# The selective scan of a two-slot network: its input product goes to a PSUM bank by halves of the channels, and the C rows come by broadcasting transfers from DRAM

**Profile.** The page is one execution under the profiler, slowest core; times in us unless marked ns, Lnnn a source line. Parts: engine busy times, 40 slices in busy tenths (PEclk is TensorE's granted clock), DMA queues, the critical chain, the costliest instruction groups (busy, mean ns, idle before and its releaser), DMA issues.

```text
span 7369.6 us, 61822 instructions
## 1 busy us (share of the span) xinstructions
PE 5443.8 (74%) x22604; PEld 2574.1 (35%) x22604; DVE 3998.2 (54%) x7759; ACT 2534.5 (34%) x3350; POOL 954.4 (13%) x437
## 2 busy tenths in 40 slices
PE   5665777877776777777777677787777867778857
PEld 2242243433324233433232424333423422433423
DVE  5646665536643765535763476553666366655133
ACT  2312523254331342245224143324433325232413
POOL 2202200002101220001200021010220022000000
PEclk8765977688877787688777788868887868777968
DMA  1000001000000000100000000020000000010010
GB/s 68 0 16 15 0 16 30 14 3 16 14 1 20 14 0 17 30 14 3 17 13 16 17 1 16 2 42 4 3 14 14 16 17 0 16 30 14 2 29 2
DMA packets 54780, 106.73 MB, mean 14 GB/s; under 512 B 8128, under 2 KB 43712, under 8 KB 47936
## 3 DMA queue, kind: packets, MB, share of 16 engines
q1 hardware_dynamic: 54464, 102.66, 6.3%
HBM read 74.18 MB, written 28.44 MB: 14 GB/s over the span
## 4 chain that ended last, share of the span: by engine, by line
PE 47%; DVE 24%; ACT 11%; issue 9%; DMA 4%; POOL 3%; SPq 1%; DVEq 0%; ACTq 0%; POOLq 0%; PEldq 0%
PE bank L1532 6%; PE bank L1542 6%; DVE arena L1319 5%; PE bank L1394 5%; ACT arena L1435 5%; PE bank L1306 4%; PE bank L668 4%; PE bank L1367 3%; PE bank L908 3%; DVE arena L701 2%; PE bank L918 2%; PE bank L1251 2%; DMA parts<-arena 2%; DVE arena L696 1%; DMA arena<-parts 1%
## 5 line engine op out<-in xcount | busy, mean ns | idle before, releaser
L1319 DVE TENSOR_REDUCE arena<-bank 128x1 f32<-128x512 f32 (+3 forms) x1536 | 850.1, 614 | 231.6 <-PE bank L1306 164.1
L1435 ACT ACTIVATE arena<-bank 128x1024 f32<-128x1024 f32 (+3 forms) x768 | 704.7, 918 | 732.7 <-PE bank L1367 468.0
L1306 PE MATMUL bank<-arena 48*128 48x512 bf16 (+3 forms) x1536 | 673.7, 506 | 264.8 <-DVE arena L1319 172.5
L707 POOL TENSOR_TENSOR arena<-arena 128x1024 f32<-128x1024 f32 x256 | 603.7, 2358 | 1581.5 <-DVE arena L701 1563.1
L1394 PE MATMUL bank<-arena 128*9 128x512 f32 (+3 forms) x3072 | 764.4, 578 | 10.7 <-ACT arena L1435 10.7
L701 DVE TENSOR_TENSOR_SCAN arena<-arena 128x1024 f32<-128x1024 f32 x256 | 691.5, 2701 | 62.0 <-ACT arena L681 54.6
L668 PE MATMUL bank<-arena,consts 128*128 128x512 f32 x1024 | 595.9, 714 | 39.9 <-POOL arena L707 39.7
L1532 PE MATMUL bank<-arena,weights 128*128 128x512 f32 x1024 | 549.5, 670 | 76.4 <-ACT arena L1551 76.4
L438 POOL TENSOR_TENSOR small<-small,mhalf 128x4 f32<-128x4 f32 x120 | 122.1, 1018 | 3684.6 <-DVE small L423 3684.2
L1542 PE MATMUL bank<-weights,arena 128*128 128x128 f32 x4096 | 509.9, 285 | 33.9 <-DVE arena L1563 33.8
L1542 PEld LDWEIGHTS bank<-weights,arena 128*128 128x128 f32 x4096 | 499.6, 201 | 91.6 <-issue 89.4
(11 more groups left out here) (279 smaller groups left out, 7199.3 us busy)
## 6 DMA issues: line engine op xcount, KB each, us to landing
parts<-arena SPq DMA_DIRECT2D x128, 192.0 KB, 2.9
arena<-parts SPq DMA_DIRECT2D x128, 192.0 KB
arena<-parts SPq DMA_DIRECT2D x128, 128.0 KB
weights<-in_wts SPq DMA_DIRECT2D x1, 9213.0 KB, 28.0
arena<-in_tables SPq DMA_DIRECT2D x32, 256.0 KB, 2.8
arena<-parts SPq DMA_DIRECT2D x128, 64.0 KB
X<-in_x SPq DMA_DIRECT2D x8, 256.0 KB, 3.0
out<-X SPq DMA_DIRECT2D x8, 256.0 KB, 2.3
```

The costliest lines, as they stand in the source:

```text
L707: g.tensor_tensor(BX(s, n), BX(s, n), CB(s, n).unsqueeze(1).to_broadcast([P, 2, T]), ALU.mult).then_inc(c.raises("state_c"), 1)
L1306: last = pe.matmul(bank(s, qt)[:, 0:n], stacks(s, QS)[r, h // 2, qt * P:(qt + 1) * P], stacks(s, KS)[r, h // 2, 0:n], start=True, stop=not ...
L1319: v.tensor_reduce(minus_max(s)[:, qt, h:h + 1], bank(s, qt)[:, 0:n], AXX, ALU.max, negate=True).then_inc(c.drains(qt), 1)
L1435: a.activation(pair_probs(s, kt, n), both_banks(s, 0, n), ACT.Exp, scale=SCORE_SCALE).then_inc(c.drains(1), 1)
```

**Starting point.**

- time, median of 3 runs: 7368.7 us (7368.11 to 7369.06)
- the profiled execution's own time: 7371.42 us
- its span in the profile: 7369.6 us
- mean granted TensorE clock: 0.788 of full speed
- PE, DVE, ACT, POOL busy: 74%, 54%, 34%, 13% of the span
- chain that ended last, by engine: PE 47%, DVE 24%, ACT 11%, issue 9%, DMA 4%, POOL 3%
- input product, L696, 128x1024: x256, mean 1205 ns
- two scans in a row in the first stretch start at: 225.76 and 230.34 us

**Computes.**

```python
def mamba_block(x, ...):                       # once forward, once on the reversed sequence
    ...
    dbl = xp @ W_xproj
    dt, Bm, Cm = (dbl[..., :R], dbl[..., R:R + N], dbl[..., R + N:])     # R = 64, N = 16
    delta = jax.nn.softplus(dt @ W_dt + b_dt)
    dA = jnp.exp(delta[..., None] * A)
    dBx = delta[..., None] * Bm[:, :, None, :] * xp[..., None]

    def step(h, inp):
        dAt, dBxt, ct = inp
        h = dAt * h + dBxt
        return (h, jnp.einsum('bdn,bn->bd', h, ct))
    _, ys = lax.scan(step, h0, (dA, dBx, Cm))   # over the tokens
    ...
```

**Patch.** The input product is written to bank 1, one half of the channels (512 columns) at a time, and the scan reads it there and writes the state to SBUF; so a state has two products and two scans on VectorE, where it had one of each. TensorE no longer broadcasts C, and ScalarE no longer copies it. ScalarE's copy of dt now takes all 96 rows of the projection, the rows of C among them; SyncE stores those 16 rows to DRAM once per direction, and for each state a transfer reads one row of 2 KB and writes it to all 128 partitions. There are three buffers for C, and a transfer waits until the state three before it has been multiplied by C. The arenas grow by 512 columns. The kinds of step (`scan0` to `scan2`, `scan_first0`, `scan_first1`) only name which buffer's semaphore is raised; the tables that map the kinds to functions and to lengths are left out of the diff here, with one entry of `SYNC` added for `c_rows_y` and `scan_y`.

```diff
@@ -88,6 +88,7 @@
 
 
 
+SCANS = ("scan_first0", "scan_first1", "scan0", "scan1", "scan2")
 NORM = {"var": 1, "rstd": 1, "normed": 1, "bank0": 1}
 RAISES = {
     "rest": {},
...
@@ -96,9 +97,9 @@
     "mamba_in": {"var": 1, "rstd": 1, "normed": 1, "bank0": 1, "bank1": 1},
     "mamba_dir": {"gate_tanh": 1, "conv": 1, "conv_tanh": 1, "conv_out": 1,
                   "bc_parts": 1, "minus_abs": 1, "exp_abs": 1, "one_plus": 1, "log": 1, "delta": 1,
-                  "bank0": 2, "bank1": 3, "bank2": 2, "bank3": 2},
-    "scan": {"decay_ready": 1, "state": 1, "state_c": 1, "summed": 1, "bank0": 1, "bank1": 1},
-    "scan_first": {"decay_ready": 1, "state": 1, "state_c": 1, "bank0": 1, "bank1": 1},
+                  "rows_out": 16, "bank0": 2, "bank1": 3, "bank2": 2, "bank3": 2},
+    **{f"scan{k}": {"decay_ready": 1, "state": 1, "state_c": 1, "summed": 1, f"c_row{k}": 16, "bank0": 1} for k in range(3)},
+    **{f"scan_first{k}": {"decay_ready": 1, "state": 1, "state_c": 1, f"c_row{k}": 16, "bank0": 1} for k in range(2)},
     "mamba_out": {"summed": 1, "gated": 1, "bank0": 1, "bank2": 1, "bank3": 1},
     "combine": {"mixed": 1, "bank0": 1, "bank1": 1, "bank2": 1},
     "moe0_in": {"exped": 1, "weighed": 1, "expert_var": 1, "expert_root": 1, "root_parts": 1,
...
@@ -147,7 +148,7 @@
 
     mamba = [("norm", 0), ("mamba_in", 0)]
     for d in range(2):
-        mamba += [("mamba_dir", d)] + [("scan_first" if n < 2 else "scan", (d, n)) for n in range(NS)] + [("mamba_out", d)]
+        mamba += [("mamba_dir", d)] + [(f"scan_first{n}" if n < 2 else f"scan{n % 3}", (d, n)) for n in range(NS)] + [("mamba_out", d)]
     mamba += [("combine", 0)]
     steps = [("load", 0)] + mamba
     experts0 = [("norm", 0), ("moe0_in", 0)]
...
@@ -327,7 +328,7 @@
         half_bg = sb("half_bg", [P, 1])
         mhalf64 = sb("mhalf64", [P, NT * H])
         mhalf = mhalf64[:, 0:NT * E]
-        ARENA = 11968
+        ARENA = 12480
         X = [sb(f"X{s}", [P, NT, P]) for s in range(SLOTS)]
         W = [sb(f"W{s}", [P, NT, P]) for s in range(SLOTS)]
         WT = [sb(f"WT{s}", [P, T]) for s in range(SLOTS)]
...
@@ -487,7 +488,8 @@
         XB, EA, W1P, LW = RING, RING + 1024, RING + 2048, RING + 3072
         DA = lambda s, n: halves(ar(s, RING + 1024 * (n % 2), 1024))
         BX = lambda s, n: halves(ar(s, RING + 2048 + 1024 * (n % 3), 1024))
-        CB = lambda s, n: ar(s, RING + 5120 + 512 * (n % 2), 512)
+        CB = lambda s, n: ar(s, RING + 5120 + 512 * (n % 3), 512)
+        c_dram = [dram(f"c_rows{s}", [NS, T], FP32) for s in range(SLOTS)]
         LAG = 2
         u2 = lambda s: ar(s, U2, T).rearrange("p (t d) -> p t d", t=NT)
         xl = lambda s, d: ar(s, XL + T * d, T)
...
@@ -545,7 +547,7 @@
 
             pe.wait_ge(c.drained(0), c.fill_before(0, 1))
             for h in range(2):
-                last = pe.matmul(bank(s, 0)[0:RK, :], w("W_x", (d * 2 + h) * 96, RK), ar(s, XC + h * T, T),
+                last = pe.matmul(bank(s, 0)[0:96, :], w("W_x", (d * 2 + h) * 96, 96), ar(s, XC + h * T, T),
                                  start=h == 0, stop=h == 1)
             last.then_inc(c.fills(0), 1)
 
...
@@ -587,7 +589,7 @@
             a.wait_ge(c.sem("conv"), c.nth("conv"))
             a.activation(ar(s, THC, 1024), ar(s, ACC, 1024), ACT.Tanh).then_inc(c.raises("conv_tanh"), 1)
             a.wait_ge(c.filled(0), c.fill(0, 1))
-            a.copy(ar(s, DTT, T)[0:RK, :], bank(s, 0)[0:RK, :]).then_inc(c.drains(0), 1)
+            a.copy(ar(s, DTT, T)[0:96, :], bank(s, 0)[0:96, :]).then_inc(c.drains(0), 1)
             for h in range(2):
                 a.wait_ge(c.filled(2 + h), c.fill(2 + h, 1))
                 a.activation(ar(s, XB + h * T, T), bank(s, 2 + h)[:, :], ACT.Identity,
...
@@ -651,10 +653,9 @@
             d, n = arg
             if n == 0:
                 pe.wait_ge(c.drained(1), c.fill_past(1))
-            for k in range(2):
-                pe.wait_ge(c.drained(k), c.fill_before(k))
-                pe.matmul(bank(s, k)[:, :], selb[0:96, k * NS + n:k * NS + n + 1].to_broadcast([96, P]),
-                                   bcp(s), start=True, stop=True).then_inc(c.fills(k), 1)
+            pe.wait_ge(c.drained(0), c.fill_before(0))
+            pe.matmul(bank(s, 0)[:, :], selb[0:96, n:n + 1].to_broadcast([96, P]),
+                      bcp(s), start=True, stop=True).then_inc(c.fills(0), 1)
             yield
             if n >= LAG:
                 sum_states(c, s, n - LAG, LAG)
...
@@ -681,29 +682,51 @@
                 last = a.activation(DA(s, n)[:, h, 1:T], ar(s, DELTA + h * T + 1, T - 1), ACT.Exp,
                                     scale=w("A", (d * 2 + h) * NS + n, 1))
             last.then_inc(c.raises("decay_ready"), 1)
-            a.wait_ge(c.filled(1), c.fill(1))
-            if n >= 2:
-                a.wait_ge(c.sem("state_c"), c.past("state_c", 1))
-            a.copy(CB(s, n), bank(s, 1)[:, :]).then_inc(c.drains(1), 1)
+
+        def c_rows_y(c, s, d):
+
+            yield
+            nc.sync.wait_ge(c.drained(0), c.fill(0, 1))
+            nc.sync.dma_start(c_dram[s], ar(s, DTT, T)[RK + NS:RK + 2 * NS, :]).then_inc(c.raises("rows_out", 16), 16)
+
+        def scan_y(c, s, arg):
+
+            d, n = arg
+            if n == 0:
+                nc.sync.wait_ge(c.sem("rows_out"), c.past("rows_out"))
+                nc.sync.wait_ge(c.filled(3), c.fill_past(3))
+                nc.sync.wait_ge(c.sem("conv_out"), c.past("conv_out"))
+            if n >= 3:
+                nc.sync.wait_ge(c.sem("state_c"), c.past("state_c", 2))
+            nc.sync.dma_start(CB(s, n), c_dram[s][n:n + 1, :].to_broadcast([P, T])).then_inc(c.raises(f"c_row{n % 3}", 16), 16)
 
         def scan_v(c, s, arg):
             d, n = arg
             if n == 0:
                 v.wait_ge(c.sem("delta"), c.past("delta"))
+                v.wait_ge(c.drained(1), c.fill_past(1))
+            else:
+                v.wait_ge(c.sem("state"), c.past("state"))
             v.wait_ge(c.filled(0), c.fill(0))
-            if n >= 3:
-                v.wait_ge(c.sem("summed"), c.past("summed", 0))
-            v.tensor_tensor(BX(s, n), halves(ar(s, DX, 1024)),
-                                    bank(s, 0)[:, :].unsqueeze(1).to_broadcast([P, 2, T]), ALU.mult).then_inc(c.drains(0), 1)
-            v.wait_ge(c.drained(0), c.fill(0))
-            v.wait_ge(c.sem("decay_ready"), c.nth("decay_ready"))
-            flat = ar(s, RING + 2048 + 1024 * (n % 3), 1024)
-            v.tensor_tensor_scan(flat, ar(s, RING + 1024 * (n % 2), 1024), flat, 0.0, ALU.mult, ALU.add).then_inc(c.raises("state"), 1)
+            for h in range(2):
+                ins = v.tensor_tensor(bank(s, 1)[:, :], ar(s, DX + h * T, T), bank(s, 0)[:, :], ALU.mult)
+                if h == 0:
+                    c.link(ins)
+                    v.wait_ge(c.sem("decay_ready"), c.nth("decay_ready"))
+                    if n >= 3:
+                        v.wait_ge(c.sem("summed"), c.past("summed", 0))
+                else:
+                    ins.then_inc(c.drains(0), 1)
+                    v.wait_ge(c.drained(0), c.fill(0))
+                ins = v.tensor_tensor_scan(BX(s, n)[:, h, :], DA(s, n)[:, h, :], bank(s, 1)[:, :], 0.0, ALU.mult, ALU.add)
+                if h == 0:
+                    c.link(ins)
+            ins.then_inc(c.raises("state"), 1)
 
         def scan_p(c, s, arg):
             d, n = arg
             g.wait_ge(c.sem("state"), c.nth("state"))
-            g.wait_ge(c.drained(1), c.fill(1))
+            g.wait_ge(c.sem(f"c_row{n % 3}"), c.nth(f"c_row{n % 3}", 16))
             g.tensor_tensor(BX(s, n), BX(s, n), CB(s, n).unsqueeze(1).to_broadcast([P, 2, T]), ALU.mult).then_inc(c.raises("state_c"), 1)
 
         def mamba_out_t(c, s, d):
...
@@ -1647,7 +1671,7 @@
                        "moe1_first": moe1_t, "moe1": moe1_t, "moe1_out": moe1_out_t})
         SCALAR.update({"lat_in": lat_in_s, "max_rows": max_rows_s,
                        "moe1_in": moe1_in_s, "moe1_first": moe1_s, "moe1": moe1_s})
-        SYNC = {"lat_in": lambda c, s, arg: tables_y(c, s, 2), "max_rows": max_rows_y, "stack": stack_y, "ret_in": lambda c, s, arg: tables_y(c, s, 0)}
+        SYNC = {"mamba_dir": c_rows_y, **scans(scan_y), "lat_in": lambda c, s, arg: tables_y(c, s, 2), "max_rows": max_rows_y, "stack": stack_y, "ret_in": lambda c, s, arg: tables_y(c, s, 0)}
         attend = {kind: attend_t for kind in ("attend_first", "attend_turn2", "attend_turn3", "attend")}
         TENSOR.update(attend)
         SCALAR.update({kind: attend_s for kind in attend})
```

More of the change, by code:

```diff
@@ L137 @@
 LENGTH = {
-    "load": 2, "norm": (2.5, 3), "mamba_in": (2.5, 4), "mamba_dir": (11, 9, 8), "scan_first": (1.5, 1.5), "scan": (1.5, 1.5), "mamba_out": (6, 3), "combine": (4, 4),
+    "load": 2, "norm": (2.5, 3), "mamba_in": (2.5, 4), "mamba_dir": (11, 9, 8), **{kind: (1.5, 1.5) for kind in SCANS}, "mamba_out": (6, 3), "combine": (4, 4),
```

(9 more changed lines are left out.)

**Effect.** Change in run time: +0.24%.

The changed kernel is slower: 7394.85 us against 7379.2 us, medians of 20 runs each (the kernel before was measured again beside it), and a ratio of 1.0024 with a 95% interval of 1.0016 to 1.0032. The prediction was 7305 us with a range of 7215 to 7400, and faster at 0.74.

The account below looks back on a forecast made before the run. VectorE alone was taken to bound the first 32 states, a changing bound among TensorE, ScalarE and VectorE the other 224. Gains of 21 and 45 us, together about 65 us, gave 7305 us, range 7215 to 7400.

Parts of the forecast that it names:

- The first stretch: First 32 states, VectorE alone setting the pace: a state goes from 4.58 to 3.9 us, 21 us back.
- Split and contention nearly cancel on VectorE: States outside the first stretch: mean scan of 2701 ns leaves about 2.6 us, so VectorE gains only in crowded moments.
- 0.2 us per state of relief, 45 us: 224 states: TensorE's dropped broadcast (0.35 us) and ScalarE's copy (0.58 us), of which 0.2 us per state counts, 45 us.
- The strongest way to the other side: SyncE's C rows behind the other slot's stacking arrive late: 128 us, giving about 7430 us; slower at 0.18.

**Why the prediction was wrong.**

**The main cause.** The prediction forecast 65 us of gain, and the changed kernel took 1.0024 of the time before, a loss of some 18 us by that ratio. The order of the four instructions on VectorE made the change slower. Product, scan, product, scan through one bank is a chain in which each waits for the one before. With both products made first and then both scans, and the C rows by transfers as in the change, the kernel ran at 0.9915 of the time before, some 80 us below the changed kernel (1.0024) by the difference of ratios. Putting back the two extra waits cost 42 us of that (0.9972), and putting back the shorter product ahead of the wait for the decay together with the late return of bank 0 cost the other 38 us (1.0024). It was not the splitting, not GpSimd's contention and not the transfers.

**The first stretch: right.** In the first stretch, where one slot runs alone and VectorE sets the pace, the prediction expected 21 us from a scan that no longer stands still beside GpSimd's multiply (4.58 less 3.9 us a state is 22 us for 32 states by its own numbers). A state there went from 4.58 to 3.96 us, and its two directions gave back 18.4 us between first and last multiply. The half scan took 1.22 us under GpSimd's multiply and without it, while the scan with both inputs in SBUF had taken 3.44 us beside it and 2.29 us alone.

That VectorE stands still while GpSimd runs, when both inputs of the scan lie in SBUF, the prediction read from one scan. The whole trace of the kernel before shows it: 135 scans with no multiply beside them take 2.29 us, and the 121 that start under one take longer by what is left of it, less 0.14 to 0.15 us (2.30 to 3.45 us; the scan at 225.76 lost 1.15 us where 1.29 us of the multiply were still to come). The input product, which reads a bank, keeps its time: 1.20 to 1.22 us in the 77 cases without a multiply beside it, 1.19 to 1.22 us in the 179 with one. In the first stretch the first product stands alone, and the second has all but its first 0.16 us under the multiply of the earlier trace rows (224.69):

```profile
220.89 1.22 DVE L696 TENSOR_TENSOR arena<-arena,bank 128x1024 f32<-128x1024 f32 x1
...
224.53 1.19 DVE L696 TENSOR_TENSOR arena<-arena,bank 128x1024 f32<-128x1024 f32 x1
```

The kernel with both products up front has scans of both kinds, and the timeline at 1784 us shows one of each under the same multiply:

```profile
1783.67 2.34 POOL L725 TENSOR_TENSOR arena<-arena 128x1024 f32<-128x1024 f32 x1
...
1783.77 1.22 DVE L718 TENSOR_TENSOR_SCAN arena<-arena,bank 128x512 f32<-128x512 f32 x1
...
1784.90 2.19 DVE L718 TENSOR_TENSOR_SCAN arena<-arena 128x512 f32<-128x512 f32 x1
```

The scan that reads the bank takes 1.22 us under a multiply, here and in the 121 other cases; the scan with both inputs in SBUF takes 2.19 us here, 1.61 to 2.33 us in the six cases under a multiply, and 1.20 us in the 250 others.

**"Split and contention nearly cancel on VectorE": right for busy time, and the wrong quantity.** The prediction set the extra instructions off against the contention that goes away, and put the sum at nothing for the states beside the other slot. There products and scans took 854.4 us of VectorE before and 857.0 us after. But 72 of the 210 intervals between the starts of GpSimd's multiplies there, one multiply per state, grew by 0.3 to 0.5 us, where the scan had not been stretched before: two instructions with some 1.2 and 2.29 us had become four that cannot overlap and take 3.96 us. Only 73 intervals gained 0.5 us or more. The step failed because the sum of busy times says nothing of the waits between the instructions.

**0.2 us per state of relief, 45 us: mis-sized, and its counterpart was missing.** The prediction let TensorE's broadcast and ScalarE's copy of C, no longer needed, give back 0.2 us at each of the 224 states beside the other slot. With the C rows by transfers alone, and the product and scan as before, the kernel ran at 0.9975. That is 18 us, or 0.08 us a state, net of what late C rows cost it. What the prediction did not have is the price of the new order: from 0.9975 to 1.0024 is 36 us, though the first stretch gives back 18 us, so the states beside the other slot lost about 54 us, 0.24 us each. This is the step that failed: for the states beside the other slot the prediction had 45 us of gain and nothing against it, and the runs show 18 us of gain and 54 us of loss.

**Where that price arises.** Three things were in the diff and were not read from it. First, the number of waits: the changed kernel has four waits between dependent instructions in a state. In the first stretch two products that don't wait for each other start 0.61 us apart and two that do 0.73 us; two scans 1.14 and 1.25 us. Putting two waits a state back, with nothing else changed, took the kernel from 0.9915 to 0.9972.

Second, the cover, the work that VectorE does before it needs the decay. In 40 of the 56 states beside the other slot where VectorE waits for the decay in the changed kernel, ScalarE starts the two exponentials when the product starts, or later. A product of 1.2 us had covered most of them (1.33 us for the two in the first stretch); half a product of 0.7 us does not, and VectorE's idle time before the decay beside the other slot went from 54.2 us (40 waits) before to 76.6 us. Moving that wait alone ahead of the second product, with four waits a state, cost 18 us; it also let TensorE wait longer for the bank (86.2 to 113.7 us), so not all of it need be the cover.

Third, the bank: B stays in bank 0 until the second product has read it, behind a whole scan, so TensorE gets it back about 2.7 us into a state. With four waits a state this cost about 15 us, with intervals that just touch; with two waits a state the times show no cost (0.9913 beside 0.9915, each some 13 us either way). The traces show one in both cases: the three first directions of slot 1 became 18 us longer with two waits a state and with four. The eight directions of slot 0 became 11 us longer with four waits, and 2 us shorter with two.

Added over the 16 directions of the traces, the three terms are 30.9 us for the waits, 20.7 us for less cover and 27.6 us for the late bank. Their sum, 79 us, is what the kernel with all three shows against the one with none (+15.6 and -63.5 us, beside the kernel before).

**The strongest way to the other side: it happened, and was small.** The prediction's only way to a slower kernel was C rows that stand behind the other slot's stacking: 8 us at each of 16 stackings, 128 us. This occurs in the three second directions of slot 1 alone. There GpSimd's multiply of the second state starts 6.8 to 8.1 us after its scan has ended, so the size was about right and the count was not. Issuing the first three rows ahead of the stacking took GpSimd's idle time for them from 115.6 to 9.7 us, and the kernel from 1.0024 to 1.0016, which the intervals do not tell apart. With both products up front the same edit gave 0.9907 beside 0.9915. A row takes 3.1 us to land, and outside these places three states ahead do hide it. The kernel came out slower, then, but not by this way, and that 7394.85 us lies inside the range of 7215 to 7400 us is luck.

**What stays open.** The two edits that make up the 38 us were measured at 18 and 15 us, each some 12 to 13 us either way, and they are not fully apart, since less cover also delays the bank. The sums over the directions (21 and 28 us) come from one trace of each kernel.

**What to carry to other kernels.**

When an instruction is split in halves through one buffer, draw the order of the halves first: each wait between dependent instructions, the work that covers another engine's result, and the point at which a shared bank goes back all follow from that order and not from the durations. Put independent halves side by side (both products, then both scans), so that they overlap (here by 0.08 us, for products and for scans) and the buffer is read early. Busy time that comes out equal is no sign that the time will: look at what the engine waits for within one unit of work, in a stretch where nothing else is going on and in one where the other engines are full. Where runs differ by less than their intervals, the length of one repeated stretch, read from the trace of each kernel, can still show which term is there.

**What the runs showed of the hardware that was not expected.**

- On VectorE an instruction that does not wait for the one before starts 0.11 to 0.12 us earlier than one that does, at 512 columns: 0.61 against 0.73 us from product to product, 1.14 against 1.25 us from scan to scan. With two such waits more at each of 256 states the kernel took 42 us longer.
- A scan of 512 columns with one input in a bank takes 1.22 us. With both inputs in SBUF, and no multiply of GpSimd beside it, it takes 1.20 us where it does not wait for the scan before it (both products up front) and 1.22 us where it does (with two more waits), so no run shows a cost of reading the bank. Under GpSimd's multiply the scan that reads the bank keeps its 1.22 us, where the scan of 1,024 columns with both inputs in SBUF went from 2.29 to 3.44 us and that of 512 columns from 1.20 to as much as 2.33 us.
- A row of 2 KB that one transfer writes to all 128 partitions lands in 3.1 us, like a plain transfer of the same 256 KB (2.9 us for the inputs in the same profile).
